# Attention with P moving through TensorE and V stationary, the division moved behind the sum, and the residual added by TensorE

**Trace summary.** The page is one execution under the profiler, slowest core; times in us unless marked ns, Lnnn a source line. Parts: engine busy times, 40 slices in busy tenths (PEclk is TensorE's granted clock), DMA queues, the critical chain, the costliest instruction groups (busy, mean ns, idle before and its releaser), DMA issues.

```text
span 1465.6 us, 34845 instructions
## 1 busy us (share of the span) xinstructions
PE 1137.6 (78%) x11474; PEld 807.0 (55%) x11475; DVE 1018.4 (69%) x2172; ACT 694.4 (47%) x1514; POOL 560.8 (38%) x597
## 2 busy tenths in 40 slices
PE   6775888888797888888897409999927999967766
PEld 5742565665555656565575207777715666643333
DVE  6788878778788878878876341111136888857997
ACT  2331656565666656666687603333313333343332
POOL 7242837648275673827500060000062333303331
PEclk9976999899998989999999759999968999975675
DMA  4514120312203022220300780111030000000000
GB/s 139 198 43 97 36 62 7 72 32 48 57 12 80 13 48 57 48 55 5 88 2 12 220 293 30 32 32 34 24 105 1 0 0 0 1 0 8 14 18 18
DMA packets 72010, 75.05 MB, mean 51 GB/s; under 512 B 34916, under 2 KB 53479, under 8 KB 71751
## 3 DMA queue, kind: packets, MB, share of 16 engines
q1 hardware_dynamic: 69240, 66.16, 16.5%
q0 software_dynamic: 2640, 7.21, 1.4%
HBM read 37.89 MB, written 10.22 MB: 33 GB/s over the span
## 4 chain that ended last, share of the span: by engine, by line
issue 28%; PE 25%; DVE 23%; POOL 6%; DVEq 5%; ACT 5%; SPq 5%; DMA 3%; POOLq 0%; ACTq 0%
DVE row_max L1256 6%; DVE PT_lo L1271 4%; PE banks L1666 4%; PE banks L1747 3%; PE banks L1950 2%; PE banks L1728 2%; PE banks L1701 2%; PE banks L1729 2%; PE banks L1763 2%; POOL sorted_x L767 2%; DVE Lr L1575 2%; DVE AT_lo L1482 2%; ACT AT_hi L1076 1%; DVE m L1571 1%; DMA XN<-lo_k 1%
## 5 line engine op out<-in xcount | busy, mean ns | idle before, releaser
L1271 DVE TENSOR_TENSOR PT_lo<-P,PT_hi 128x1024 f16<-128x1024 f32 (+1 forms) x192 | 221.5, 1155 | 8.3 <-ACT PT_hi L942 4.7
L1256 DVE TENSOR_REDUCE row_max<-banks 128x4 f32<-128x512 f32 x288 | 187.5, 681 | 52.1 <-PE banks L1701 37.3
L934 ACT ACTIVATE P<-banks 128x512 f32<-128x512 f32 (+1 forms) x320 | 165.0, 561 | 77.3 <-PE banks L1731 40.1
L1701 PE MATMUL banks<-K,Q 128*128 128x256 f16 (+3 forms) x480 | 124.2, 316 | 73.8 <-DMA XN<-lo_k 40.9
L942 ACT ACTIVATE PT_hi<-P 128x1024 f16<-128x1024 f32 (+1 forms) x192 | 161.8, 843 | 1.5 <-PE banks L1747 0.9
L1728 PE MATMUL banks<-Q,K 128*128 128x512 f16 (+3 forms) x384 | 133.7, 348 | 3.2 <-DMA Qz<-shift 3.2
L1747 PE MATMUL banks<-V_hi,PT_hi 128*128 128x65 f16 x1152 | 132.7, 200 | 1.3 <-DVE PT_lo L1271 1.2
L1747 PE MATMUL banks<-V_lo,PT_hi 128*128 128x64 f16 x1152 | 132.4, 198 | 0.0
L1747 PE MATMUL banks<-V_hi,PT_lo 128*128 128x65 f16 x1152 | 131.8, 198 | 0.0
L1729 PE MATMUL banks<-Qz,XN 128*128 128x512 f16 (+3 forms) x384 | 130.8, 348 | 0.0
L1666 PE MATMUL banks<-xnT,w_qk 128*128 128x512 f16 x384 | 102.4, 410 | 25.1 <-DVE row_max L1256 11.7
(11 more groups left out here) (276 smaller groups left out, 3010.7 us busy)
## 6 DMA issues: line engine op xcount, KB each, us to landing
W<-in_L_ffn_W SPq DMA_DIRECT2D x16, 1024.0 KB, 12.0
x_in<-in_x SPq DMA_DIRECT2D x16, 512.0 KB, 4.1
K<-hi SPq DMA_DIRECT2D x64, 128.0 KB, 2.4
Q<-hi SPq DMA_DIRECT2D x32, 128.0 KB, 2.3
Q<-lo_q SPq DMA_DIRECT2D x32, 128.0 KB, 2.4
Qz<-hi SPq DMA_DIRECT2D x32, 128.0 KB, 2.3
XN<-lo_k SPq DMA_DIRECT2D x32, 128.0 KB, 2.4
sorted_x<-zeros POOLq DMA_DIRECT2D x23, 128.0 KB, 4.5
```

The lines of the kernel that those rows point to most:

```text
L934: nc.scalar.activation(P[:, s % 3, a:e], bank(at)[:, 0:e - a], ACT.Exp).then_inc(probs_ready, 1)
L1256: nc.vector.tensor_reduce(row_max[:, h, 4 * u:4 * u + 4], bank(at).rearrange("p (c t) -> p c t", c=4), AX.X, ALU.max).then_inc(row_max_rea ...
L1271: nc.vector.tensor_tensor(PT_lo[:, s % 3, 0:w], P[:, s % 3, 0:w], PT_hi[:, s % 3, 0:w], ALU.subtract).then_inc(PT_lo_ready, 1)
L1701: last = nc.tensor.matmul(dst, Q2[:, par, h, b * T + q * 128:b * T + (q + 1) * 128], K2[:, par, h, b * T + ks[0] * 128:b * T + (ks[-1] + 1 ...
```

**Old kernel.**

- time, median of 3 (lowest to highest): 1469.53 us (1464.3 to 1472.17)
- profiled execution, own time / span: 1467.45 us / 1465.6 us
- TensorE matmul busy: 1137.6 us (78%), 11474 instructions
- VectorE busy: 1018.4 us (69%)
- ScalarE busy: 694.4 us (47%)
- GpSimd busy: 560.8 us (38%)
- mean granted TensorE clock: 0.883 of full speed
- chain of waits that ended last: issue 28%, TensorE 25%, VectorE 23%, GpSimd 6%, ScalarE 5%

**Computes.**

```python
q = einsum('bsd,hdk->bshk', x, W_Q) + b_Q      # k, v alike; q and k are rotated
scores = where(causal, einsum('bqhd,bkhd->bhqk', q, k) / 8.0, -inf)
pattern = softmax(scores, axis=-1)
z = einsum('bhqk,bkhd->bqhd', pattern, v)
out = einsum('bqhd,hdm->bqm', z, W_O) + b_O
h = h + out
```

**Change tried.** The roles in P·V are exchanged: 128 columns stay stationary (64 of V and 64 of ones for the high part, or of zeros for the low part), and up to 512 columns of P move. The result comes out transposed, with z of one head on 64 partitions and the sum of P, repeated, on the other 64. ScalarE copies both to SBUF; VectorE takes the reciprocal of 512 columns and multiplies once for both heads and four query tiles; ScalarE then adds the bias of V in place. The transposes of z are gone. H is added inside the output projection by a matmul with the identity, and ScalarE writes the result back to H; VectorE's addition is gone. In the preparation of the weights, one pass over the fp32 copy is gone, and the scaling of q moves to the eviction of the projection.

```diff
-            V_hi = sb("V_hi", [128, 2, TILES, 2, 65], f16, st)
-            V_lo = sb("V_lo", [128, 2, TILES, 2, 64], f16, st)
+            V_hi = sb("V_hi", [128, 2, TILES, 3, 64], f16, st)
+            V_lo = sb("V_lo", [128, 2, TILES, 3, 64], f16, st)
...
+            sums = sb("sums", [128, 512], stack=st)
...
+        zT = xn[:].rearrange("p u d -> p (u d)").rearrange("p (q t) -> p q t", q=2)
...
+        BIASES = {3: (-1, 3), 7: (0, 0), 15: (0, 1), 19: (0, 2)}
...
+            nc.gpsimd.memset(V_hi[:, :, :, 1, :], 1.0)
+            nc.gpsimd.memset(V_lo[:, :, :, 1, :], 0.0)
...
-            def divide(hp, n, first):
+            def copy_z(hp, n, first):
...
-                for t in range(4):
-                    last = nc.scalar.activation(z[:, quad % 2, t, 64 * h:64 * h + 64], bank(4 + n % 2)[:, 65 * t:65 * t + 64],
-                                                ACT.Identity, scale=inv_sum[:, n % 2, t:t + 1])
-                last.then_inc(z_divided, 1)
+                nc.scalar.activation(sums[mine, :], bank(4 + h)[other, :], ACT.Copy)
+                nc.scalar.activation(zT[mine, quad % 2, :], bank(4 + h)[mine, :], ACT.Copy).then_inc(z_copied, 1)
...
-            def evac_zT(hp, quad, k):
-                act.wait_ge(z_transposed, 4 * hp + quad + 1)
+            def bias_zT(hp, quad):
+                act.wait_ge(z_divided, 4 * hp + quad + 1)
                 alone(act)
-                nc.scalar.activation(zT[:, quad % 2, :], bank(k), ACT.Identity, bias=b_v[:, bass.ds(hp, 1)]).then_inc(zT_ready, 1)
+                nc.scalar.activation(zT[:, quad % 2, :], zT[:, quad % 2, :], ACT.Identity, bias=b_v[:, bass.ds(hp, 1)]).then_inc(zT_ready, 1)
+
+            def write_heads(hp, k, at):
+                act.wait_ge(out_projected, 8 * hp + k + 1)
+                alone(act)
+                nc.scalar.activation(H[:, 2 * k:2 * k + 2, :], bank(at).rearrange("p (t d) -> p t d", t=2), ACT.Copy).then_inc(h_attended, 1)
...
-            def invert(hp, n):
-                dve.wait_ge(PV_done, NS * hp + ENDS[n] + 1)
-                sums = bank(4 + n % 2)[:, 0:260].rearrange("p (t x) -> p t x", x=65)[:, :, 64]
-                nc.vector.reciprocal(inv_sum[:, n % 2, :], sums).then_inc(inverse_sum_ready, 1)
-
-            def add_heads(hp, k, at):
-                dve.wait_ge(out_projected, 8 * hp + k + 1)
-                hh = H[:, 2 * k:2 * k + 2, :]
-                nc.vector.tensor_tensor(hh, bank(at).rearrange("p (t d) -> p t d", t=2), hh, ALU.add).then_inc(h_attended, 1)
+            def divide(hp, quad):
+                dve.wait_ge(z_copied, 8 * hp + 2 * quad + 2)
+                nc.vector.reciprocal(sums[:], sums[:])
+                dve.drain()
+                nc.vector.tensor_tensor(zT[:, quad % 2, :], zT[:, quad % 2, :], sums[:], ALU.mult).then_inc(z_divided, 1)
...
                 for k, q, w, at in parts:
-                    for t in range(w):
-                        cols = slice((at + t) * 128, (at + t + 1) * 128)
-                        c = 65 * (q + t - 4 * G)
-                        for X, V, wide in ((PT_hi, V_hi, 65), (PT_hi, V_lo, 64), (PT_lo, V_hi, 65)):
-                            last = nc.tensor.matmul(bank(4 + n % 2)[:, c:c + wide], X[:, s % 3, cols], V[:, par, 8 * b + k, h, 0:wide],
-                                                    start=first, stop=True, skip_group_check=True)
-                            first = False
+                    rows, into = slice(at * 128, (at + w) * 128), slice((q - 4 * G) * 128, (q - 4 * G + w) * 128)
+                    for X, V in ((PT_hi, V_hi), (PT_lo, V_hi), (PT_hi, V_lo)):
+                        last = nc.tensor.matmul(bank(4 + h)[:, into], V[:, par, 8 * b + k, h:h + 2, :].rearrange("p g d -> p (g d)"), X[:, s % 3, rows],
+                                                start=first, stop=True, skip_group_check=True)
+                        first = False
                 last.then_inc(PV_done, 1)
-
-            def transpose_z(hp, quad, at):
...
             def project_out(hp, par, k, at):
...
                 for t in range(2):
                     c = (2 * (k % 2) + t) * 128
-                    last = nc.tensor.matmul(bank(at)[:, t * 256:(t + 1) * 256], zT[:, k // 2 % 2, c:c + 128], w_o[:, par, :], start=True, stop=True)
+                    into = bank(at)[:, t * 256:(t + 1) * 256]
+                    nc.tensor.matmul(into, zT[:, k // 2 % 2, c:c + 128], w_o[:, par, :], start=True, stop=False)
+                    last = nc.tensor.matmul(into, const("ident"), H[:, 2 * k + t, :], start=False, stop=True)
                 last.then_inc(out_projected, 1)
```

More of the change, by code:

```diff
@@ L121, in build @@
             w_in = sb("w_in", [128, 2, KC, 128], stack=st)
-            w_qk = sb("w_qk", [128, 2, KC, 128], stack=st)
             w_v = sb("w_v", [128, KC, 128], stack=st)
@@ L144, in build @@
             shift = sb("shift", [16, 2, 128], f16, st)
-            inv_sum = sb("inv_sum", [128, 2, 4], stack=st)
+            sums = sb("sums", [128, 512], stack=st)
             P = sb("P", [128, 3, T], stack=st)
@@ L148, in build @@
             PT_lo = sb("PT_lo", [128, 3, T], f16, st)
-            z = sb("z", [128, 2, 4, 128], stack=st)
-            zT = sb("zT", [128, 2, 512], stack=st)
         with ExitStack() as st:
@@ L277, in build @@
         wqk_permuted = sem("wqk_permuted")
-        wqk_sorted = sem("wqk_sorted")
         wqk_hi_ready = sem("wqk_hi_ready")
@@ L306, in build @@
         PV_done = sem("PV_done")
-        inverse_sum_ready = sem("inverse_sum_ready")
+        z_copied = sem("z_copied")
         z_divided = sem("z_divided")
-        z_transposed = sem("z_transposed")
         zT_ready = sem("zT_ready")
@@ L417, in build @@
         NQK, NV, NM = 8, 4, 36
-        PER = {"qk": NQK, "v": NV, "max": NM, "shift": 2, "zt": 4, "out": 8}
+        PER = {"qk": NQK, "v": NV, "max": NM, "shift": 2, "out": 8}
+        BIASES = {3: (-1, 3), 7: (0, 0), 15: (0, 1), 19: (0, 2)}
         BESIDE = [
@@ L423, in build @@
             [("qk", 1, 1), ("max", 0, 29), ("max", 0, 30)],
-            [("zt", -1, 3), ("qk", 1, 2), ("max", 0, 31)],
+            [("qk", 1, 2), ("max", 0, 31)],
             [("out", -1, 6), ("max", 0, 32), ("max", 0, 33)],
@@ L427, in build @@
             [("max", 0, 34), ("max", 0, 35)],
-            [("zt", 0, 0), ("qk", 1, 4), ("shift", 0, 1)],
+            [("qk", 1, 4), ("shift", 0, 1)],
             [("out", 0, 0), ("qk", 1, 5), ("v", 1, 0)],
@@ L435, in build @@
             [("max", 1, 7), ("max", 1, 8)],
-            [("zt", 0, 1), ("max", 1, 9), ("max", 1, 10)],
+            [("max", 1, 9), ("max", 1, 10)],
             [("out", 0, 2), ("max", 1, 11), ("max", 1, 12)],
@@ L439, in build @@
             [("max", 1, 15), ("max", 1, 16), ("max", 1, 17)],
-            [("zt", 0, 2), ("max", 1, 18), ("shift", 1, 0)],
+            [("max", 1, 18), ("shift", 1, 0)],
             [("out", 0, 4), ("max", 1, 19)],
@@ L444, in build @@
             [("v", 1, 3), ("max", 1, 23)]]
-        AFTER = [("zt", 0, 3), ("out", 0, 6), ("out", 0, 7)]
+        AFTER = [("out", 0, 6), ("out", 0, 7)]
         SIDE_BANKS = (3, 6, 7)
@@ L691, in _ @@
             nc.gpsimd.memset(Qz[:], 0.0)
-            nc.gpsimd.memset(V_hi[:, :, :, :, 64:65], 1.0)
+            nc.gpsimd.memset(V_hi[:, :, :, 1, :], 1.0)
+            nc.gpsimd.memset(V_lo[:, :, :, 1, :], 0.0)
             nc.gpsimd.memset(Kz[:], 0.0).then_inc(rest_zeroed, 1)
@@ L706, in permute @@
                 alone(pool)
[L707 to L713, removed]
+                parts = [(w_in[:, j, :, :].rearrange("p c (h f q r) -> p (c h) f q r", h=2, f=2, q=2)[:, :, f, :, :],
+                          [w_qk16[:, k, j, :, :].rearrange("p c (h q f r) -> p (c h) q f r", h=2, f=2, q=2)[:, :, :, f, :] for k in range(2)])
+                         for j in range(2) for f in range(2)]
+                for src, (high, low) in parts:
+                    last = nc.gpsimd.tensor_scalar(high, src, 1.0, 0.0, ALU.mult, ALU.add)
+                last.then_inc(wqk_hi_ready, 1)
+                pool.wait_ge(wqk_hi_ready, hp + 1)
                 alone(pool)
-                nc.gpsimd.tensor_scalar(w_qk16[:, 0, :, :, :], w_qk[:], 1.0, 0.0, ALU.mult, ALU.add).then_inc(wqk_hi_ready, 1)
-                pool.wait_ge(wqk_hi_ready, hp + 1)
-                nc.gpsimd.tensor_tensor(w_qk16[:, 1, :, :, :], w_qk[:], w_qk16[:, 0, :, :, :], ALU.subtract).then_inc(wqk_permuted, 1)
+                for src, (high, low) in parts:
+                    last = nc.gpsimd.tensor_tensor(low, src, high, ALU.subtract)
+                last.then_inc(wqk_permuted, 1)
                 pool.wait_ge(wv_in, 32 * hp + 32)
@@ L920, in evac_qk @@
                 alone(act)
-                nc.scalar.activation(qf[:, m % 2, :], bank(b), ACT.Identity,
+                nc.scalar.activation(qf[:, m % 2, :], bank(b), ACT.Identity, scale=1.0 if m % 2 else 1.0 / SCALE,
                                      bias=b_in[:, m % 2, bass.ds(hp, 1)]).then_inc(qk_biased, 1)
```

(66 more changed lines are left out.)

**Forecast.** The prediction took TensorE and VectorE, both near their limit in the attention stage, to bound the kernel. TensorE's added 129 us less 45 us taken in by its free time gave +84 us: 1553 us, range 1515 to 1595.

**Outcome.** The kernel now needs 12.1% more time.

The changed kernel takes 1646.66 us (median of 4, 1643.95 to 1648.6) against 1469.74 us: ratio 1.1208, 95% interval 1.1172 to 1.1244, 177 us slower. The profiled execution has a span of 1641.8 us against 1465.6 us.

What follows compares the result with a forecast made beforehand.

Steps and rivals of the forecast that it cites:

- TensorE's waits would take in part of the new work: Attention stage: TensorE's free 16 us in 100, some 113 us, take in 45 of its 129 us of added work.
- The other part of that sum: TensorE in the attention stage: P·V +84 us, adding H +60 us, z transposes -15 us, sum +129 us.
- the 4 us piece: VectorE's division, 32 times: reciprocal 3.4 us and multiplication about 0.7 us; holds up row maxima for which TensorE's next banks wait.
- The wide reciprocal: VectorE, 32 reciprocals of 512 columns: 6.7 ns a column, 3.4 us each by estimate, 109 us in all.
- the forecast pace: P·V on TensorE: six 512-column matmuls take 1.31 us, one of 384 columns 0.164 us; 1152 take 188 us.
- The addition of H: Output projection on TensorE: a second fp32 matmul of the projection's size, 0.94 us per unit, 64 units, +60 us.
- The exchange of P and V: P·V on TensorE: 104 us become 188 us, +84 us; the 32 z transposes go, -15 us.

**Why the prediction failed.**

The direction was right, the size was not: 1553 us were forecast with a range to 1595, and it became 1647 us.

**The cause of the slowdown.** About 120 of the 177 us come from the division on VectorE, above all from its reciprocal: a piece of 4.04 us (a reciprocal of 512 columns, 3.35 us, and a multiplication, 0.69 us) 32 times in the attention stage. With the reciprocal alone left out, which leaves z multiplied by the sum, the kernel took 1526.5 us, 120 us less; the whole piece put into the old kernel, where nobody waits for its result, cost 120 us by itself. Putting the addition of H back on VectorE gave 46 us, and 43 us with the reciprocal left out as well, which came to 1483.5 us. The 15 us that remain are the exchange of P and V with all else that the change brought.

**The step that failed: that TensorE's waits would take in part of the new work.** The prediction added 129 us of matmuls and let 45 us of them vanish in TensorE's free time, on the ground that it had 16 us free in 100. The waits did not shrink by 45 us, they grew by 57 us, from 103 to 160 us of the stage: the 102 us between the two are about what the forecast lacks (94 us). Without the reciprocal the waits did shrink, by 28.5 us, from 103.3 to 74.8 us.

The other part of that sum came out near by luck. TensorE's busy time in the stage grew by 122 us where the prediction added 129, but 30 us of the 122 are matmuls at a slower clock; with the reciprocal left out it grew by 92 us (650.6 against 558.4).

**Why they grew: the block was priced by VectorE's share of busy time.** The prediction sized the 4 us piece rightly and even said that it holds up the row maxima, but gave that no term of its own. By its sum VectorE's work still fitted into the stage: it had been busy 539 us of 662, and was to get 76 us more. In fact TensorE fills three banks in turn, many of them with scores of which VectorE must take the row maxima before the bank is free again; when VectorE is away for 4 us, TensorE stops: in one case 3.73 us for a row maximum and 1.11 us for the top scores. The same added VectorE work in the old kernel, about 134 us, cost 120 us in 32 pieces of 4 us at the places of the division, and 48 us in 128 pieces of 1 us spread over 16 of the 24 steps of a pair, without the steps ahead of the top scores. How much of the difference is the length of a piece and how much its place, that pair of runs does not say.

**A second cost that the prediction did not have: the clock.** Behind the stop of 3.73 and 1.11 us matmuls of 512 columns started every 0.43 us, ahead of it every 0.22 us; the granted clock had gone from 1.00 to 0.50, the lower of its two levels. With the reciprocal left out the same matmuls kept TensorE busy 30 us less (650.6 against 680.4 us), at a mean clock of 0.97 instead of 0.92. The old kernel had 0.93, so the division took back a clock that the rest of the change raised. In the old kernel the 32 pieces of 4 us added 36 us of this kind, the 128 pieces of 1 us added 4 us. The Trainium skill, in "TensorE: Matmul & The Clock Gate", section "HAM oscillation — how this bites in real kernels", tells of waits for DMA within a loop that send TensorE back to its half rate, so that the work behind each wait starts slowly. This trace agrees for a wait for VectorE, with 0.43 us a matmul for some 4 us behind the stop.

**The place of the block.** In two of four cases the division stood directly ahead of the last row maxima and the top scores, for which TensorE's next unit waits. In the 9 us from the start of each division TensorE was idle 87 us in sum at these 16, and 44 us at the other 16. Moving the first kind by one step, behind the top scores, with no change of work, brought 55 us (1591.4 us), though new waits of up to 3.3 us for z appeared.

**What held.** The wide reciprocal was put at 3.4 us and took 3.35 us: 3347 ns for 512 columns and 953 ns for 128 make 6.2 ns a column, where the multiplication of 512 columns takes 714 ns in all. The Trainium skill, in "VectorE: DVE Perf Modes", section "First, the fixed hardware budget", says that Reciprocal runs as an iterative division with a repeat count of 8. The slow columns agree with an iterative division; the count itself no run here shows. P·V runs at the forecast pace, six matmuls of 512 columns in 1.29 us. The addition of H was put at 0.94 us a unit and is 0.86 us, 55 us in sum; 46 us show in the time when VectorE adds H instead, so this work was hardly hidden. The exchange of P and V was the other way round: the prediction gave it 69 us of TensorE by the sum (84 more for P·V, 15 less for transposes), of which only 15 us show. With the reciprocal left out and H added by VectorE, TensorE was busy 42 us longer than in the old kernel and idle 28.5 us less.

**What stays open.** Why the addition of H costs most of its length and the exchange of P and V so little of its own was not tried; one difference is that the exchange also took away most of the waits for z (17.8 us before) and those for a DMA that brings operands of the scores (25.7 us before). The multiplication behind the reciprocal was not taken away by itself, and short pieces were not tried at the very places of the long ones, so length and place stay unseparated.

**What to carry to other kernels.**

Price an added instruction on a shared, in-order engine twice: by what it adds to the engine's sum, and by how long it keeps the engine away from the buffers that the neighbour waits for. If it is longer than the work that those buffers hold, the neighbour can stand still for the rest each time, however much idle time the engine has on average. Here moving half of the long pieces behind the step that the neighbour waits for gave 55 of 120 us back; and added work of the same size, in pieces a quarter as long and spread over more steps, cost 48 us instead of 120. An idle share of the busiest engine is not room for new work while the same change lengthens the waits that make up that share.

**What the runs showed of the hardware that was not expected.**

A stop of TensorE can cost more than its length: behind one of 3.73 and 1.11 us the matmuls ran for some 4 us at 1.2 GHz (0.43 us for 512 columns instead of 0.22 us). Over the 32 divisions that was 30 us in the changed kernel and 36 us with the same pieces put into the old one. Not every division had it: at the seven that stand in the third step of a pair the clock of the 9 us from their start was 1.00. With 128 pieces of 1 us in the old kernel the mean granted clock of the stage was 0.94 and the cost of this kind 4 us; with a multiplication behind each of them, 211 us of added work in all, it was 0.91 and 25 us.
